# Weighted values of a cross-attention on 32-column strips of the TensorE array, in one group per batch

## The chip, the cores and the metric

The kernel runs on one core of a Trainium2 chip. The core has TensorE (matmul, rows PE for the multiplications and PEld for the loading of their stationary operand), VectorE (DVE), ScalarE (ACT), GpSimd (POOL) and SyncE (SP, which issues DMAs). The engines run beside each other and meet through semaphores only; each executes its own list of instructions in order. The metric is the device time of one execution in microseconds (us), as a median of several runs.

## The reference

For 64 batches of 128 tokens (width 128) the reference computes a gated cross-attention and then a mixture of experts:

```
x = x + tanh(g_xattn) * xattn(layernorm(x), ctx, ctx)    # 16 heads of 8, 77 context rows of width 64
x = x + tanh(g_ffn)   * ffn(layernorm(x))                # 8 experts, the 2 best per token, hidden 512

xattn: q = x@Wq + bq ; k = ctx@Wk + bk ; v = ctx@Wv + bv
       attn = softmax(q k^T / sqrt(8)) over the 77 context rows, for each head
       out = concat_heads(attn @ v) @ Wo + bo
```

The change touches `attn @ v` alone, the weighted values.

## The kernel before, in words

The first half of the execution (to some 450 us) is the attention, as a software pipeline over batches: `steps` calls a `step(k)` per engine, first unrolled, then in a hardware loop of 8 steps per turn, then unrolled again. In step k an engine works on batch k (query projection), k-1 (scores, maxima, exponentials), k-2 (weighted values), k-3 (output projection) and k-5 (router logits). The second half sorts tokens to experts and runs them; the change leaves its instructions alone.

Two units. The 16 heads of a batch are treated as two units x = 0 and 1 of 8 heads each. A unit's softmax weights `p` hold, for each head, 64 context rows and then, for all 8 heads, the 13 remaining ones. They are turned (transposed) by TensorE into `pair_ps`, 128 rows at a time, so that one block holds the 64 rows of two heads; ACT copies three blocks and DVE the fourth and the rest into `pt`.

Weighted values before. `weighted(x)` adds five float32 matmuls into the same 128x128 piece of `av_ps`: one with `v_rest` (13 rows of 8 heads, 104 partitions) and four with `v_pairs`, one for each pair of heads. The stationary operand of each is 128 columns wide, since all five write all 128 output rows: rows 0 to 63 are the sums of 8 heads x 8 values, rows 64 to 127 the sums of the weights, by columns of ones. `v_pairs` is therefore mostly zeros; it is a tile of 128 x 8192 elements that is set to zero once at the start and in which only small blocks are rewritten.

Order on TensorE in a step. First a part of the preparation of a later context group (four batches share one; `phase` = k mod 4): phase 0 turns context rows, phase 1 projects keys, phase 2 and 3 project values into `misc_ps`, L1021 to L1038. Then `scores` (L965, 12 matmuls on 32-row strips of the array), `turn_weights` of unit 1 of batch k-2 (L987 to L992), `weighted(0)` (L1003, L1007), the turning of normalized rows and attention output into `misc_ps` (L1056 to L1061), `less_maxima(0)` (L977: it subtracts the row maxima inside PSUM, after DVE has found them), `weighted(1)`, the projections (L1072 to L1078), `less_maxima(1)`, the turning back of the weighted sums (L1086), and `turn_weights` of unit 0 of batch k-1.

`misc_ps` is one PSUM buffer for the context part and for L1056 to L1061. Before L1056 overwrites it, `quad_read` waits for whoever reads the context part: ACT alone in phase 0 (`ctxT_sb`), DVE in phase 1 (`k_done`, L670), ACT and DVE in phase 2 (`v_odd_done`, L675) and DVE in phase 3 (`v_rest_done`, L680). On DVE these three stand behind `maxima(0)` (L653), which waits for the scores of the same step. ACT's `oT` copy (L567) follows the weighted sums, its `qst` (L571) the projections, and DVE's L709, L716, L722 follow those.

Of the kernel before, what the change touches and what calls it, by code (L numbers as in the profile page):

```python
# [9 lines left out]
ALU = mybir.AluOpType  # L10
# [4 lines left out]
DK = 8  # L15
EPS = 1e-5
HI = 64
# [9 lines left out]
def flamingo(nc, x, ctx_in, g_xattn, g_ffn, Wq, bq, Wk, bk, Wv, bv, Wo, bo, Wg, bg, W1, b1, W2, b2, out):  # L27
    B, T, D = x.shape
    KV, DC = ctx_in.shape[1:]
    CB = 4  # L30
# [5 lines left out]
    RR = HALF * RK  # L36
    HVALS = HALF * DK
    CH = 4
    SCALE = float(1.0 / (DK ** 0.5))

# [15 lines left out]
    with es:  # L56
# [5 lines left out]
        def sb(name, shape, dt=F32):  # L62
            return es.enter_context(nc.sbuf_tensor(name, shape, dt))
# [11 lines left out]
        headmask = sb("headmask", [128, CH])  # L75
        restmask = sb("restmask", [RR, HALF])
        wq = sb("wq", [D, D])
# [17 lines left out]
        km = sb("km", [128, 2, 2, CH, LK], F32R)  # L95
        v_pairs = sb("v_pairs", [128, 2, CB, HALF, 128])
        v_rest = sb("v_rest", [RR, 2, CB, 2, 128])
# [4 lines left out]
        oT = sb("oT", [128, 2 * T])  # L102
        rden = sb("rden", [T, 2, HALF])
        cc = sb("cc", [T, 2, D])
# [44 lines left out]
        def part(space, start, *dims):  # L149
            size = 1  # L150
            for d in dims:
                size *= d
            view = space[:, start:start + size]
            if len(dims) == 2:
                return view.rearrange("p (a b) -> p a b", b=dims[1])
            return view.rearrange("p (a b c) -> p a b c", b=dims[1], c=dims[2])

        late = v_pairs[:, :, :, :, :].rearrange("p u b j c -> p (u b j c)")
        O_XG = max(2 * BUNDLE + 2 * FC * TILE, PICKS * RB * 2 * D)
        O_YB = O_XG + 2 * SUB * (D + 1)  # L160
        O_NROW = O_YB + 2 * SUB * D
        wbuf = part(late, 0, 2, BUNDLE)
        hT = part(late, 2 * BUNDLE, 2, FC, TILE)
# [219 lines left out]
        def _(pool):  # L383
# [3 lines left out]
            def make(instruction):  # L387
# [13 lines left out]
            make(nc.gpsimd.affine_select(out=restmask[:, :], in_=restmask[:, :], compare_op=ALU.is_ge, fill=0.0,  # L401
                                         base=0, pattern=[[-RK, HALF]], channel_multiplier=1))
            make(nc.gpsimd.affine_select(out=restmask[:, :], in_=restmask[:, :], compare_op=ALU.is_ge, fill=0.0,
                                         base=RK - 1, pattern=[[RK, HALF]], channel_multiplier=-1))

# [221 lines left out]
        def _(dve):  # L627
# [7 lines left out]
            dve.wait_ge(masks_made, 5)  # L635
            pairs = v_pairs[:, :, :, :, :].rearrange("p u b j c -> p (u b j) c")
            nc.vector.memset(pairs[0:HI, :, HVALS:HVALS + DK], 1.0).then_inc(masks_made, 1)
            nc.vector.memset(pairs[HI:128, :, HVALS + DK:HVALS + 2 * DK], 1.0).then_inc(masks_made, 1)
            dve.wait_ge(const_made, 5)
# [4 lines left out]
            nc.vector.tensor_copy(  # L644
                v_rest[:, :, :, :, HVALS:128].rearrange("p u b x (h d) -> p (u b x) h d", d=DK),
                restmask[:, :].unsqueeze(1).unsqueeze(3).broadcast_to([RR, 2 * CB * 2, HALF, DK])).then_inc(masks_made, 1)

            def step(k, u, turn):
# [16 lines left out]
                if has_quad(k):  # L665
                    c, _, phase = quad(k, u, turn)
                    buf = 1 - u // CB
                    if phase == 1:
                        dve.wait_ge(kh_done, c + 1)
                        nc.vector.tensor_tensor(kst[:, buf, 1, :], misc_ps[:, 0:CB * KV], kst[:, buf, 0, :].bitcast(F32),  # L670
                                                ALU.subtract).then_inc(k_done, 1)
                    if phase == 2:
                        dve.wait_ge(v_pairs_ps, c + 1)
                        at(dve, av_done, 8 * c - 8)
                        nc.vector.tensor_copy(  # L675
                            v_pairs[HI:128, buf].rearrange("p b j c -> p (b j) c")[:, :, DK:2 * DK],
                            misc_ps[HI:128, :].rearrange("p (j c) -> p j c", c=2 * DK)[:, :, DK:2 * DK]).then_inc(v_odd_done, 1)
                    if phase == 3:
                        dve.wait_ge(v_rest_ps, c + 1)
                        nc.vector.tensor_tensor(  # L680
                            v_rest[:, buf, :, :, 0:HVALS].rearrange("p b x (h d) -> p (b x) h d", d=DK),
                            misc_ps[0:RR, :].rearrange("p (a h c) -> p a h c", h=HALF, c=DK),
                            restmask[:, :].unsqueeze(1).unsqueeze(3).broadcast_to([RR, 2 * CB, HALF, DK]),
                            ALU.mult).then_inc(v_rest_done, 1)
                if has(k, 2):
# [38 lines left out]
                if has(k, 2):  # L724
                    b = k - 2
                    back = av_ps[:, 2 * T:4 * T].rearrange("p (x s h d) -> p x s h d", x=2, s=2, d=DK)
                    dve.wait_ge(back_ps, b + 1)
                    nc.vector.reciprocal(rden[:, :, :], back[:, :, 1, :, 0]).then_inc(rden_done, 1)
                    dve.wait_ge(rden_done, b + 1)
                    at(dve, turn_ps, k)  # L730
                    nc.vector.tensor_tensor(
                        cc[:, u % 2, :].rearrange("p (x h d) -> p x h d", x=2, d=DK), back[:, :, 0],
                        rden[:, :, :].unsqueeze(3).broadcast_to([T, 2, HALF, DK]), ALU.mult).then_inc(cc_done, 1)
                if has(k, -2):
# [198 lines left out]
        def _(pe):  # L933
# [21 lines left out]
            def step(k, u, turn):  # L955
# [37 lines left out]

                def weighted(x):
                    b = k - 2
                    buf, j = half_of(u, 2)
                    if x == 0:
                        at(pe, cc_done, b)
                    pe.wait_ge(ptA_sb, 2 * b + (x + 1))
                    pe.wait_ge(ptB_sb, 2 * b + (x + 1))  # L1000
                    sums = av_ps[:, x * T:(x + 1) * T]
                    pairs = v_pairs[:, buf, j].rearrange("p j c -> p (j c)")
                    nc.tensor.matmul(sums, v_rest[:, buf, j, x, :], pt[0:RR, x, 4 * T:5 * T], start=True, stop=False)  # L1003
                    for c in range(CH):

                        first = x * CH * 128 + c * (128 - 2 * DK)
                        last = nc.tensor.matmul(sums, pairs[:, first:first + 128], pt[:, x, c * T:(c + 1) * T],  # L1007
                                                start=False, stop=(c == CH - 1))
                    last.then_inc(av_done, 1)

# [34 lines left out]
                if has(k, 2):  # L1045
                    turn_weights(k - 2, 1)
                    weighted(0)
                if has_turn(k):
# [16 lines left out]
                if has(k, 2):  # L1065
                    weighted(1)
                if has_turn(k):
# [95 lines left out]
```

## Time and profile before

| | us |
|---|---|
| median of 3 runs | 971.14 (969.33 to 971.93) |
| the profiled execution | 969.2 |
| its span, first to last instruction | 967.5 |
| matmul busy, whole span | 693.3 (72%) |
| VectorE busy, whole span | 647.5 (67%) |
| ScalarE / GpSimd busy | 392.0 (41%) / 502.6 (52%) |

The rows shown further down give for each group of instructions line, engine, operation and tile; a timeline row begins with the start and the length in us, merges equal neighbours (x8: eight of them), and ends in brackets with the idle time before it and what ended that. A float32 matmul of the program appears as two instructions on PE and two on PEld. Matmuls overlap in the pipeline, so the distance between starts, and not the length of one, tells what a matmul costs.

### The profile page before, as it was taken

The numbers are of one execution on the slowest core, as the hardware profiler recorded it, in microseconds if no ns is written. First come the engines' busy times: TensorE is split into PE (matmuls) and PEld (weight loads), VectorE is DVE, ScalarE is ACT, GpSimd is POOL, SyncE is SP. The second block draws the span as 40 slices with busy tenths as digits, with TensorE's granted clock in tenths as the row PEclk, the third lists the DMA queues.
The fourth block names the chain that finished last, engine by engine and source line by source line (L and its number), as shares of the span: only waits on it lengthen the run. The fifth ranks groups of instructions, "written<-read, shape, count | busy, mean of one in ns | idle before, by whom it ended". The sixth has DMA issues, their size and how long they took to land.

```text
span 967.5 us, 21927 instructions
## 1 busy us (share of the span) xinstructions
PE 693.3 (72%) x6162; PEld 647.6 (67%) x6162; DVE 647.5 (67%) x1944; ACT 392.0 (41%) x997; POOL 502.6 (52%) x626
## 2 busy tenths in 40 slices
PE   2799999999999999999300000002999999999900
PEld 1689899898989889898200000002999999999900
DVE  5788888888888888887662222225667666666658
ACT  1355555555555555555300000001555555555500
POOL 0555454555455454555127777774555555555510
PEclk9999999999999999999655555555999999999965
DMA  2000111110101166100001111111222222222269
GB/s 64 26 5 27 37 59 36 58 36 34 57 31 30 36 209 142 34 2 2 0 12 54 52 52 52 52 52 47 71 76 77 78 76 76 76 76 76 66 226 309
DMA packets 71586, 62.44 MB, mean 65 GB/s; under 512 B 16514, under 2 KB 65156, under 8 KB 71556
## 3 DMA queue, kind: packets, MB, share of 16 engines
q1 hardware_dynamic: 43680, 30.20, 10.8%
q0 software_dynamic: 8704, 17.91, 5.6%
q10 hardware_dynamic: 19172, 13.98, 4.6%
q8 instruction: 14, 0.23, 0.1%
q14 instruction: 16, 0.13, 0.0%
HBM read 30.46 MB, written 31.60 MB: 64 GB/s over the span
## 4 chain that ended last, share of the span: by engine, by line
PE 71%; issue 10%; POOL 8%; DVE 6%; DMA 2%; DVEq 1%; ACT 1%; POOLq 0%; SPq 0%
PE pair_ps L1132 13%; PE av_ps L1007 12%; POOL routed L476 8%; PE pair_ps L987 5%; PE s_ps L965 4%; PE s_ps L977 4%; PE s_ps L1122 4%; PE s_ps L1121 4%; PE s_ps L1123 4%; PE av_ps L1003 3%; PE misc_ps L1031 2%; PE misc_ps L1038 2%; PE misc_ps L1108 2%; PE misc_ps L1072 2%; PE misc_ps L1074 1%
## 5 line engine op out<-in xcount | busy, mean ns | idle before, releaser
L488 POOL DMA_INDIRECT expert_out<-v_pairs,row_now x144 | 142.2, 987 | 116.6 <-DVE v_pairs L901 93.6
L476 POOL DMA_INDIRECT routed<-v_pairs,slot_now x128 | 126.0, 984 | 68.4 <-issue 36.6
L1108 PE MATMUL misc_ps<-ident,v_pairs 128*128 128x128 f32 x144 | 28.3, 279 | 183.4 <-DMA v_pairs<-routed 182.4
L430 POOL TENSOR_TENSOR rstd<-var_eps,half_power 128x2 f32 (+1 forms) x69 | 48.3, 700 | 201.7 <-DVE var_eps L700 201.7
L613 ACT ACTIVATE v_pairs<-s_ps,v_pairs 128x256 f32<-128x256 f32 x288 | 112.8, 474 | 75.3 <-PE s_ps L1123 75.3
L1108 PEld LDWEIGHTS misc_ps<-ident,v_pairs 128*128 128x128 f32 x144 | 18.3, 144 | 184.7 <-issue 184.7
L1132 PE MATMUL pair_ps<-v_pairs 128*128 128x128 f32 x1152 | 140.1, 275 | 0.0
L1007 PE MATMUL av_ps<-pt,v_pairs 128*128 128x128 f32 x1024 | 135.2, 275 | 0.0
L1132 PEld LDWEIGHTS pair_ps<-v_pairs 128*128 128x128 f32 x1152 | 134.8, 192 | 0.1
L1007 PEld LDWEIGHTS av_ps<-pt,v_pairs 128*128 128x128 f32 x1024 | 124.5, 191 | 0.0
L653 DVE TENSOR_REDUCE mx<-s_ps 128x8 fp32r<-128x616 f32 x128 | 102.2, 798 | 25.3 <-PE s_ps L965 23.3
L604 ACT ACTIVATE xgT<-misc_ps 128x256 fp32r<-128x256 f32 x72 | 27.6, 383 | 222.8 <-PE misc_ps L1108 222.8
L845 DVE TENSOR_SCALAR v_pairs<-xs,rstd,shift 128x256 f32 (+1 forms) x64 | 26.6, 415 | 118.4 <-DMA routed<-v_pairs,slot_now 118.3
L1121 PE MATMUL s_ps<-xgT,w_now 128*128 128x256 f32 x288 | 88.1, 306 | 0.0
L532 ACT ACTIVATE pt<-pair_ps 128x384 f32<-128x384 f32 x128 | 63.3, 494 | 60.5 <-PE pair_ps L987 58.6
L705 DVE SCALAR_TENSOR_TENSOR shift<-moments,rstd 128x2 f32 (+1 forms) x69 | 69.3, 1004 | 22.7 <-POOL rstd L430 22.7
L1122 PE MATMUL s_ps<-xgT,w_low_now 128*128 128x256 f32 x288 | 82.0, 285 | 0.0
L1123 PE MATMUL s_ps<-xgT_low,w_now 128*128 128x256 f32 x288 | 81.9, 284 | 0.0
L438 POOL TENSOR_TENSOR km<-kst,headmask 128x616 fp32r<-128x616 f32 x64 | 78.0, 1218 | 0.0
L524 ACT ACTIVATE p<-s_ps 128x512 f32<-128x512 f32 x128 | 76.2, 595 | 0.7 <-PE s_ps L977 0.7
L560 ACT ACTIVATE tT<-misc_ps 128x384 f32<-128x384 f32 (+2 forms) x69 | 32.2, 467 | 87.2 <-PE misc_ps L1061 79.8
L987 PE MATMUL pair_ps<-ident,p 128*128 128x128 f32 x384 | 66.8, 283 | 0.5 <-ACT pt L532 0.5
(153 smaller groups left out, 1700.4 us busy)
## 6 DMA issues: line engine op xcount, KB each, us to landing
routed<-empty ACTq DMA_DIRECT2D x12, 774.0 KB, 4.6
v_pairs<-routed SPq DMA_DIRECT2D x72, 129.0 KB, 2.1
v_pairs<-expert_out SPq DMA_DIRECT2D x16, 512.0 KB, 5.7
xs<-in_x SPq DMA_DIRECT2D x8, 512.0 KB, 3.8
arena<-in_L_ffn_W SPq DMA_DIRECT2D x2, 2048.0 KB, 10.9
out_x<-xs ACTq DMA_DIRECT2D x16, 256.0 KB, 5.9
expert_out<-v_pairs,row_now POOLq DMA_INDIRECT x144
arena<-in_L_ffn_W SPq DMA_DIRECT2D x4, 512.0 KB, 6.6
```

Of the source, the lines that this page charges most:

```text
L438: nc.gpsimd.tensor_tensor(km[:, u % 2, :, :, 0:KV], kst[:, place_, :, j * KV:(j + 1) * KV].bitcast(F32).unsqueeze(2).broadcast_to([128, 2, ...
L476: nc.gpsimd.indirect_dma_start(out=routed, out_offset=bass.IndirectOffsetOnAxis(ap=slot_now[:, u, c:c + 1], axis=0), in_=nrow[:, u, c, :], ...
L488: nc.gpsimd.indirect_dma_start(out=expert_out, out_offset=bass.IndirectOffsetOnAxis(ap=row_now[:, u, s_:s_ + 1], axis=0), in_=yb[:, u, s_, ...
L524: nc.scalar.activation(p[:, x, 0:HALF * HI].rearrange("q (t r k) -> q t r k", t=2, k=HI), scores[:, :, :, 0:HI], ACT.Exp, scale=SCALE)
L613: nc.scalar.activation(hT[:, v, c, :], st_ps[:, v, c // 2, (c % 2) * TILE:(c % 2 + 1) * TILE], ACT.Gelu_apprx_tanh, bias=wbuf[:, v, O_B1 + ...
L653: nc.vector.tensor_reduce(mx[:, x, :], s_ps[:, 2 * x:2 * x + 2, 0:CH * LK].rearrange("q t (r k) -> q t r k", k=LK)[:, :, :, 0:KV], AX.X, A ...
L987: last = nc.tensor.transpose(pair_ps[:, 0, c * T:(c + 1) * T], p[:, x, c * T:(c + 1) * T], ident[:, :])
L1007: last = nc.tensor.matmul(sums, pairs[:, first:first + 128], pt[:, x, c * T:(c + 1) * T], start=False, stop=(c == CH - 1))
L1121: nc.tensor.matmul(dst, high, xgT[:, v, :], start=True, stop=False)
L1122: nc.tensor.matmul(dst, low, xgT[:, v, :], start=False, stop=False)
L1123: last = nc.tensor.matmul(dst, high, xgT_low[:, v, :], start=False, stop=True)
L1132: last = nc.tensor.matmul(pair_ps[:, u, s_ * D:(s_ + 1) * D], hT[:, u, c, s_ * 128:(s_ + 1) * 128], wbuf[:, u, O_W2 + c * D:O_W2 + (c + 1) ...
```

## The change

`v_pairs` becomes 32 columns wide per pair of heads: 16 columns of values of two heads and 16 of ones. Each of the four pair matmuls of a unit now writes only its own 32 output rows, `av_ps[c * 32:(c + 1) * 32]`, that is, it uses one 32-column strip of the array. The output rows are ordered by pairs of heads; `v_rest`, its mask, the reciprocals and the scaled output follow that order. Both units stand in one `weighted()`: first the two matmuls with `v_rest` over all 128 columns, then eight on strips. The call for unit 0 that stood ahead of L1056 is gone; the whole group stands where `weighted(1)` stood, behind `less_maxima(0)`. The late stage's buffers, which lay in `v_pairs`, get a tile of their own name (`late`) of the size that they need, and `v_pairs` is a part of it.

```diff
-        v_pairs = sb("v_pairs", [128, 2, CB, HALF, 128])
+        late = sb("late", [128, O_NROW + ROWS_DEEP * 2 * (D + 1)])
+        v_pairs = late[:, 0:2 * CB * HALF * CT].rearrange("p (u b j c) -> p u b j c", u=2, b=CB, j=HALF)
...
-                def weighted(x):
+                def weighted():
                     b = k - 2
                     buf, j = half_of(u, 2)
-                    if x == 0:
-                        at(pe, cc_done, b)
-                    pe.wait_ge(ptA_sb, 2 * b + (x + 1))
-                    pe.wait_ge(ptB_sb, 2 * b + (x + 1))
-                    sums = av_ps[:, x * T:(x + 1) * T]
-                    pairs = v_pairs[:, buf, j].rearrange("p j c -> p (j c)")
-                    nc.tensor.matmul(sums, v_rest[:, buf, j, x, :], pt[0:RR, x, 4 * T:5 * T], start=True, stop=False)
-                    for c in range(CH):
-
-                        first = x * CH * 128 + c * (128 - 2 * DK)
-                        last = nc.tensor.matmul(sums, pairs[:, first:first + 128], pt[:, x, c * T:(c + 1) * T],
-                                                start=False, stop=(c == CH - 1))
-                    last.then_inc(av_done, 1)
+                    at(pe, cc_done, b)
+                    pe.wait_ge(ptA_sb, 2 * b + 2)
+                    pe.wait_ge(ptB_sb, 2 * b + 2)
+                    for x in range(2):
+                        nc.tensor.matmul(av_ps[:, x * T:(x + 1) * T], v_rest[:, buf, j, x, :],
+                                         pt[0:RR, x, 4 * T:5 * T], start=(x == 0), stop=False, skip_group_check=True)
+                    for x in range(2):
+                        for c in range(CH):
+                            last = nc.tensor.matmul(av_ps[c * CT:(c + 1) * CT, x * T:(x + 1) * T],
+                                                    v_pairs[:, buf, j, x * CH + c, :], pt[:, x, c * T:(c + 1) * T],
+                                                    start=False, stop=True, skip_group_check=True)
+                    last.then_inc(av_done, 2)
...
                 if has(k, 2):
                     turn_weights(k - 2, 1)
-                    weighted(0)
...
                 if has(k, 2):
-                    weighted(1)
+                    weighted()
```

On TensorE, in a step of phase 3 inside the loop (`mx` are the row maxima, `xn` and `cc` the rows turned into `misc_ps`; the bracket names the semaphores waited for), the order before is:

```order
L992 MATMUL pair_ps<-ident,p 104x128
L1003 MATMUL av_ps<-pt,v_rest 128x128 [waits ptB_sb,ptA_sb,cc_done]
L1007 MATMUL av_ps<-pt,v_pairs 128x128 x4
L1054 REGISTER_ALU [waits v_rest_done]
L1056 MATMUL misc_ps<-ident,xn 128x128 [waits xn_done]
L1059 MATMUL misc_ps<-ident,cc 128x128 [waits cc_done]
L1061 MATMUL misc_ps<-ident,xn 128x128
L973 REGISTER_ALU
L977 MATMUL s_ps<-mx,neg_ident 128x312 [waits max_done]
L977 MATMUL s_ps<-mx,neg_ident 128x312
L1003 MATMUL av_ps<-pt,v_rest 128x128 [waits ptB_sb,ptA_sb]
L1007 MATMUL av_ps<-pt,v_pairs 128x128 x4
```

And in the same step of the changed kernel:

```order
L994 MATMUL pair_ps<-ident,p 104x128
L1054 REGISTER_ALU [waits v_rest_done]
L1056 MATMUL misc_ps<-ident,xn 128x128 [waits xn_done]
L1059 MATMUL misc_ps<-ident,cc 128x128 [waits cc_done]
L1061 MATMUL misc_ps<-ident,xn 128x128
L975 REGISTER_ALU
L979 MATMUL s_ps<-mx,neg_ident 128x312 [waits max_done]
L979 MATMUL s_ps<-mx,neg_ident 128x312
L1003 MATMUL av_ps<-pt,v_rest 128x128 [waits ptB_sb,ptA_sb,cc_done]
L1003 MATMUL av_ps<-pt,v_rest 128x128
L1007 MATMUL av_ps<-pt,late 32x128 x8
L1072 MATMUL misc_ps<-tT,wq 128x128 [waits turn_sb]
```

The wait for `v_rest_done` now follows the turned weights directly, with no weighted values ahead of it. On DVE, in the same step of the kernel before, the work that this wait is for stands here:

```order
L653 TENSOR_REDUCE mx<-s_ps 128x8 [waits less_done]
L680 TENSOR_TENSOR v_rest<-misc_ps,restmask 104x8x64 [waits v_rest_ps]
L661 COPY pt<-pair_ps 128x256 [waits av_done,ptB_ps]
L688 REGISTER_ALU
L690 BN_AGGR moments<-stats 128x2 [waits stats1_done]
```

In the changed kernel the same place of DVE reads:

```order
L655 TENSOR_REDUCE mx<-s_ps 128x8 [waits less_done]
L682 TENSOR_TENSOR v_rest<-misc_ps,restmask 104x32x16 [waits v_rest_ps]
L663 COPY pt<-pair_ps 128x256 [waits av_done,ptB_ps]
L690 REGISTER_ALU
L692 BN_AGGR moments<-stats 128x2 [waits stats1_done]
```

Nothing has moved on DVE; only line numbers and the shape of L680's operands differ.

## Rows read from the trace of the kernel before

**Rows 1.** Page, 40 slices of the span: matmul busy share, granted clock, in tenths.

```profile
PE   2799999999999999999300000002999999999900
PEclk9999999999999999999655555555999999999965
```

**Rows 2.** Busy time by engine, 48 to 450 us: PE, PEld, DVE, ACT, POOL; granted clock.

```profile
48.00:450.00 402.00, 399.67 (x3701) 362.26 (x3700) 333.80 (x962) 225.15 (x579) 210.36 (x300) 1.00 0.17 50
```

**Rows 3.** Groups by line and shape, whole span: busy us, mean ns of one.

```profile
L1007 PE MATMUL av_ps<-pt,v_pairs 128*128 128x128 f32 x1024 | 135.2, 275 | 0.0
L1007 PEld LDWEIGHTS av_ps<-pt,v_pairs 128*128 128x128 f32 x1024 | 124.5, 191 | 0.0
L965 PE MATMUL s_ps<-km,qst 32*128 32x312 f32 x768 | 45.5, 339 | 0.8 <-ACT p L526 0.8
```

**Rows 4.** Timeline of a phase 3 step, TensorE's weight loads and DVE's context part.

```profile
205.81 0.91 PEld L1038 LDWEIGHTS misc_ps<-wv,ctx_rest 65*104 65x104 f32 x8 [0.23 <-DVE logits L722]
...
206.86 0.45 PEld L965 LDWEIGHTS s_ps<-km,qst 32*128 32x128 f32 x12
...
207.50 0.31 PEld L987 LDWEIGHTS pair_ps<-ident,p 128*128 128x128 f32 x3 [0.19 <-issue]
...
207.99 0.30 PEld L1003 LDWEIGHTS av_ps<-pt,v_rest 104*128 104x128 f32 x2
...
208.22 0.97 PEld L1007 LDWEIGHTS av_ps<-pt,v_pairs 128*128 128x128 f32 x8
...
208.40 0.68 DVE L680 TENSOR_TENSOR v_rest<-misc_ps,restmask 104x512 f32<-104x512 f32 x1
...
209.21 0.14 PEld L1056 LDWEIGHTS misc_ps<-ident,xn 128*128 128x128 f32 x1
...
209.49 0.30 PEld L977 LDWEIGHTS s_ps<-mx,neg_ident 128*128 128x128 f32 x2
...
209.74 0.32 PEld L1003 LDWEIGHTS av_ps<-pt,v_rest 104*128 104x128 f32 x2
...
210.87 0.30 PEld L1072 LDWEIGHTS misc_ps<-tT,wq 128*128 128x128 f32 x2
```

**Rows 5.** Timeline of the phase 0 step behind it.

```profile
214.16 0.80 DVE L653 TENSOR_REDUCE mx<-s_ps 128x8 fp32r<-128x616 f32 x1
...
214.87 0.41 DVE L661 COPY pt<-pair_ps 128x256 f32<-128x256 f32 x1
...
215.89 0.30 PEld L977 LDWEIGHTS s_ps<-mx,neg_ident 128*128 128x128 f32 x2
...
216.14 0.32 PEld L1003 LDWEIGHTS av_ps<-pt,v_rest 104*128 104x128 f32 x2
...
216.84 1.04 DVE L705 SCALAR_TENSOR_TENSOR shift<-moments,rstd 128x2 f32 x1 [0.30 <-POOL rstd L430]
...
217.28 0.30 PEld L1072 LDWEIGHTS misc_ps<-tT,wq 128*128 128x128 f32 x2
...
218.56 0.35 DVE L709 SCALAR_TENSOR_TENSOR qst<-misc_ps,bq_col,qst 128x128 fp32r<-128x128 f32 x1 [0.67 <-ACT qst L571]
```

**Rows 6.** Timeline, DVE's context part and L1056 in phases 2 and 1.

```profile
201.53 0.43 DVE L675 COPY v_pairs<-misc_ps 64x256 f32<-64x256 f32 x1
...
202.19 0.14 PEld L1056 LDWEIGHTS misc_ps<-ident,xn 128*128 128x128 f32 x1
...
221.66 0.47 DVE L670 TENSOR_TENSOR kst<-misc_ps,kst 128x308 fp32r<-128x308 f32 x1
...
222.25 0.14 PEld L1056 LDWEIGHTS misc_ps<-ident,xn 128*128 128x128 f32 x1
```

**Rows 7.** Timeline of the start: DVE's zeros, ACT's table, TensorE's first work.

```profile
3.99 6.88 DVE L632 MEMSET v_pairs<- 128x8192 f32 x1 [1.66 <-issue]
...
6.89 1.28 ACT L540 ACT_TABLE_LOAD   x1 [6.89 <-issue]
...
15.71 0.55 PEld L1021 LDWEIGHTS misc_ps<-ident,ctx_rows 77*65 77x65 f32 x4 [15.71 <-issue]
```

More of the change, by code:

```diff
@@ L36, in flamingo @@
     RR = HALF * RK
-    HVALS = HALF * DK
     CH = 4
+    PAIR = 2 * DK
+    CT = 2 * PAIR
     SCALE = float(1.0 / (DK ** 0.5))
@@ L75, in flamingo @@
         headmask = sb("headmask", [128, CH])
-        restmask = sb("restmask", [RR, HALF])
+        restmask = sb("restmask", [RR, HALF * DK])
         wq = sb("wq", [D, D])
@@ L102, in flamingo @@
         oT = sb("oT", [128, 2 * T])
-        rden = sb("rden", [T, 2, HALF])
+        rden = sb("rden", [T, HALF, 2])
         cc = sb("cc", [T, 2, D])
@@ L156, in part @@
             return view.rearrange("p (a b c) -> p a b c", b=dims[1], c=dims[2])
-        late = v_pairs[:, :, :, :, :].rearrange("p u b j c -> p (u b j c)")
         O_XG = max(2 * BUNDLE + 2 * FC * TILE, PICKS * RB * 2 * D)
@@ L401, in _ @@
             make(nc.gpsimd.affine_select(out=restmask[:, :], in_=restmask[:, :], compare_op=ALU.is_ge, fill=0.0,
-                                         base=0, pattern=[[-RK, HALF]], channel_multiplier=1))
+                                         base=0, pattern=[[-RK, HALF], [0, DK]], channel_multiplier=1))
             make(nc.gpsimd.affine_select(out=restmask[:, :], in_=restmask[:, :], compare_op=ALU.is_ge, fill=0.0,
-                                         base=RK - 1, pattern=[[RK, HALF]], channel_multiplier=-1))
+                                         base=RK - 1, pattern=[[RK, HALF], [0, DK]], channel_multiplier=-1))
             def routing_consts(k):
@@ L635, in _ @@
             dve.wait_ge(masks_made, 5)
-            pairs = v_pairs[:, :, :, :, :].rearrange("p u b j c -> p (u b j) c")
-            nc.vector.memset(pairs[0:HI, :, HVALS:HVALS + DK], 1.0).then_inc(masks_made, 1)
-            nc.vector.memset(pairs[HI:128, :, HVALS + DK:HVALS + 2 * DK], 1.0).then_inc(masks_made, 1)
+            pairs = v_pairs.rearrange("p u b j c -> p (u b j) c")
+            nc.vector.memset(pairs[0:HI, :, PAIR:PAIR + DK], 1.0).then_inc(masks_made, 1)
+            nc.vector.memset(pairs[HI:128, :, PAIR + DK:CT], 1.0).then_inc(masks_made, 1)
             dve.wait_ge(const_made, 5)
@@ L644, in _ @@
             nc.vector.tensor_copy(
-                v_rest[:, :, :, :, HVALS:128].rearrange("p u b x (h d) -> p (u b x) h d", d=DK),
-                restmask[:, :].unsqueeze(1).unsqueeze(3).broadcast_to([RR, 2 * CB * 2, HALF, DK])).then_inc(masks_made, 1)
+                v_rest[:, :, :, :, :].rearrange("p u b x (c s d) -> p (u b x) c s d", s=2, d=PAIR)[:, :, :, 1],
+                restmask[:, :].rearrange("p (c d) -> p c d", d=PAIR).unsqueeze(1).broadcast_to(
+                    [RR, 2 * CB * 2, CH, PAIR])).then_inc(masks_made, 1)
             def step(k, u, turn):
@@ L680, in step @@
                         nc.vector.tensor_tensor(
[L681 to L684, printed above, removed]
+                            v_rest[:, buf].rearrange("p b x (c s d) -> p (b x) c s d", s=2, d=PAIR)[:, :, :, 0],
+                            misc_ps[0:RR, :].rearrange("p (a c d) -> p a c d", c=CH, d=PAIR),
+                            restmask[:, :].rearrange("p (c d) -> p c d", d=PAIR).unsqueeze(1).broadcast_to(
+                                [RR, 2 * CB, CH, PAIR]), ALU.mult).then_inc(v_rest_done, 1)
                 if has(k, 2):
@@ L725, in step @@
                     b = k - 2
-                    back = av_ps[:, 2 * T:4 * T].rearrange("p (x s h d) -> p x s h d", x=2, s=2, d=DK)
+                    back = av_ps[:, 2 * T:4 * T].rearrange("p (j s h d) -> p j s h d", j=HALF, s=2, d=DK)
                     dve.wait_ge(back_ps, b + 1)
@@ L731, in step @@
                     nc.vector.tensor_tensor(
-                        cc[:, u % 2, :].rearrange("p (x h d) -> p x h d", x=2, d=DK), back[:, :, 0],
-                        rden[:, :, :].unsqueeze(3).broadcast_to([T, 2, HALF, DK]), ALU.mult).then_inc(cc_done, 1)
+                        cc[:, u % 2, :].rearrange("p (j h d) -> p j h d", j=HALF, d=DK), back[:, :, 0],
+                        rden[:, :, :].unsqueeze(3).broadcast_to([T, HALF, 2, DK]), ALU.mult).then_inc(cc_done, 1)
                 if has(k, -2):
```

## The prediction

> **What bounds the kernel now.** Read the page's slices first: TensorE is busy for nine tenths or more in two stretches, at the full level of its clock, and nearly idle between them [rows 1]. The change touches the first stretch only, the attention. Then take the busy times from 48 to 450 us: TensorE 399.67 of 402.00 us, DVE 333.80, the others far below [rows 2]. TensorE is the bound, with DVE at 83% as the next. Since matmuls overlap, "busy" would hide small gaps, so the third view is the timeline of single steps [rows 4, 5], in which the starts of weight loads follow each other without a hole. The last question there is which TensorE instructions start just when another engine has finished. There are such: in the phase 3 step DVE's L680 ends at 208.40 + 0.68 = 209.08, and L1056 starts at 209.21 [rows 4]; in phase 1 L670 ends at 222.13 and L1056 starts at 222.25 [rows 6]. In three of four steps the weighted values of unit 0 therefore lie beside DVE's context part: they fill a time in which TensorE could not go on anyway.
>
> **What one pair matmul costs.** 64 batches x 8 pair matmuls are 512, and the trace has 1024 multiplications and 1024 weight loads [rows 3]: each float32 matmul is two instructions, in a row, on the same columns. Eight of them occupy 0.97 us from the first weight load to the last one's end [rows 4], and one load takes 0.19 [rows 3], so they start (0.97 - 0.19) / 7 = 0.11 us apart. A unit of 10 instructions goes from 209.74 to 210.87, that is 1.13 us [rows 4].
>
> **The group on strips.** No row shows column strips; the nearest are the scores, on row strips. Their 12 matmuls of 312 columns last from 206.86 to the next full-width load at 207.50, 0.64 us [rows 4]. Two full-width matmuls of 312 columns (L977) take 209.74 - 209.49 = 0.25, so 12 in file would take 1.5 us: strips do run beside each other, four at a time, three rounds of 0.125, 0.38 in all. But the scores go strip by strip, 0 1 2 3, with one instruction each. The pair matmuls go 0 0 1 1 2 2 3 3, since each is two instructions on one strip. If a second one cannot start before the first has left its strip, and nothing behind it starts earlier, then the second half of one matmul runs beside the first half of the next, and no more: 8 matmuls take 8 + 1 = 9 times 0.11, 0.99 us, where they took 16 x 0.11 = 1.76. That is the value I take. The bounds are 4 x 0.11 = 0.44 (all four strips always full) and 1.76 (no overlap).
>
> The array must also change from full width to strips and back. For the scores this shows twice. 0.64 - 0.38 = 0.26 us are lost on the way through. Ahead of them, the eight L1038 loads end at 206.72 and the first score load starts at 206.86, while in a full-width run the next load begins 0.08 before the last one's end (0.19 long, 0.11 apart); L1038's loads are shorter, for them I take 0.06, so 0.20 more. Together 0.46 is the upper bound; the lower is 0, if a change between full width and column strips needs no emptying. A load of 32 columns should expose less than one of 128, so I take 0.35.
>
> The Trainium skill, in "TensorEngine Tiling (Array Packing)", section Theoretical Speedup, gives up to four times for a dimension of 32 or less. "TensorE: Matmul & The Clock Gate", Part 3, says that matmuls start and end strictly in program order, and gives 2.38 times for three column strips. By the first the eight would take an estimated 0.44 us, and the kernel the 956 of rival 1; by the 2.38 an estimated 0.74, and the kernel some 974; by the strict order with two instructions per matmul 0.99, the forecast. The four-at-a-time scores bear out overlap; no run here shows how a float32 pair behaves.
>
> **The sum of the moved block.** Behind `less_maxima(0)` stood 1.13 us. Now stand the two rest matmuls (4 x 0.11 = 0.45), the change of width (0.35) and the pairs (0.99): 1.79, or +0.66. All behind it (projections, ACT's qst, DVE's L709 to L722, the next context part, the next scores) starts that much later.
>
> **What the place ahead of L1056 gives back.** Without `weighted(0)` the turned weights end at 207.99 [rows 4], 1.13 after the scores' start, and L1056 could start there. It waits for DVE:
> - Phase 3: L680 stands behind maxima(0), which follows the scores. L1056 stays at 209.21. Gain 0.
> - Phase 1: the same with L670. Only the about 0.05 by which TensorE was late anyway. Gain 0.
> - Phase 2: L675 ends at 201.96; with the 0.13 of phase 3 between the two, L1056 can start at 202.09 instead of 202.19 [rows 6]. Gain 0.10.
> - Phase 0: ACT alone is waited for, early. L977 waits for maxima(0), which ends at 214.96; it starts at about 215.01 instead of 215.89. Its two take 0.25, and the group then waits for the copy that ends at 215.28: 215.33 instead of 216.14 [rows 5]. Gain 0.81.
>
> So in steps of phase 1 to 3 the group costs +0.66, less 0.10 in phase 2; in phase 0 and in the last six steps, which have no context part, 0.66 - 0.81 = -0.15. The weighted group occurs in steps 2 to 65: 58 with a context part (14 of phase 1, 15 each of 2 and 3, 14 of phase 0) and 6 without. 44 x 0.66 = 29.0, less 15 x 0.10 = 1.5, less 20 x 0.15 = 3.0: +24.5 us.
>
> **Start.** DVE zeroes 8192 columns in 6.88 us, and TensorE's first instruction follows DVE's list at 15.71 [rows 7]. 2048 columns take a quarter, 1.72; -5.16 us. ACT's table is there at 8.17, before the new start at 10.55, so I count all of it; if another load is late, it is as little as 0.
>
> **At nothing.** The reciprocals, the scaled output and the context product on DVE read and write as many elements as before. They lie beside TensorE's wait or behind `logits`; uncovered, a tenth more on L680's 0.68 would be 0.07 in each phase 3 step, 1 us in all. The masks on POOL grow from 8 to 64 columns, beside the zeros.
>
> **Sum.** 24.5 - 5.2 = +19.3. On the profiled execution (969.2; its span is 967.5) that is 988.5; the median of the runs is 971.1, 1.9 above the profiled one, so 990.
>
> **Rivals.**
> 1. *Four strips always full* (faster). For it: the scores' rounds. Against it: the doubled instructions. The group is 0.45 + 0.35 + 0.44 = 1.24, +0.11. Phases 1 to 3: 44 x 0.11 - 1.5 = 3.3. Otherwise 0.11 - 0.81 = -0.70, of which DVE allows 0.66, since L709, at 218.56, cannot come before L705's end at 217.88 and a little [rows 5]: 20 x 0.66 = 13.2. With the start 3.3 - 13.2 - 5.2 = -15.1: 956. It is faster than before as soon as the pairs take under about 0.69 at my price of the change of width.
> 2. *No emptying* between the widths, pairs as forecast (0.99): 0.35 less in 64 steps, 19.3 - 22.4 = -3.1: 968.
> 3. *The strips don't run at once.* For it: only row strips are seen, each with its own partitions, while four column strips read all 128. Then 16 x 0.11 = 1.76, +1.43: 44 x 1.43 - 1.5 + 20 x 0.62 = 73.8, less 5.2: +68.6, 1040.
> 4. *The clock falls* in the new waits of about 1 us per step. Against it: it stood at full level through the stretch [rows 2], and fell to half only where TensorE was idle for slices [rows 1]. At half, the matmul part of a step of nearly 7 us takes up to twice as long: over 1,200.
>
> **How the numbers follow.** Forecast 0.53; rival 1 0.15; rival 2 0.10; rival 3 0.14; rival 4 0.02; 0.06 for mixtures, two thirds of them slower. The forecast's own range follows from the change of width: at 0.20 it is 64 x 0.15 = 9.6 less, 980; at 0.46, 7.0 more, 997. The whole range goes down past rival 1 to 953 and up to 1003, and leaves out rivals 3 and 4. About 0.3% (968.2 to 974.1) is what a measurement can tell from no change. Faster: rival 1, half of rival 2 and a third of the mixtures, 0.22; the same: the other half of rival 2 less a little, 0.04; slower 0.74.
>
> **What would show it.** In the profile after: TensorE's first instruction near 10.5 us; L1056 in phase 3 about 2.35 us behind the scores' start as before, with an idle time of about 1 us ahead of it that names DVE's context part; eight pair matmuls (16 instructions) in about 1 us, each strip's second starting with the next strip's first; some 0.2 us of gap ahead of the first strip's and of the first projection's load; steps of phase 1 to 3 longer by 0.6, of phase 0 slightly shorter. Wrong would be: 16 instructions in under 0.7 us, no gap at the change of width, or L1056 earlier than the end of DVE's context part.

## The result and the profile after

The changed kernel takes 958.38 us (median of 4 runs, 956.29 to 958.95) against 971.07 of the kernel before beside it: ratio 0.9868 [0.9847, 0.9888]. It is 1.3% faster where 2% slower was forecast. The profiled execution takes 958.66, its span is 956.9; before, 969.2 and 967.5.

The page of the changed kernel: busy share and granted clock in 40 slices, to be held against [rows 1].

```profile
PE   3988989888888889899100000004999999999900
PEclk9999999999999999999555555556999999999965
```

TensorE in the attention has fallen from nine tenths throughout to eight and nine: there are holes now. The busy times of a stretch of the attention, columns as in [rows 2], and a short stretch of it at the lower level of the clock:

```profile
48.00:440.00 392.00, 348.28 (x3642) 278.96 (x3641) 330.57 (x943) 223.10 (x568) 206.80 (x293) 1.00 0.17 51
...
378.40:381.60 3.20, 3.20 (x26) 2.56 (x25) 2.14 (x5) 1.39 (x4) 2.33 (x3) 0.50 0.00 0
```

The weight loads fell most: PEld 278.96 of 392 us, where [rows 2] has 362.26 of 402. The pair matmuls by form, for [rows 3]:

```profile
L1007 PE MATMUL av_ps<-pt,late 128*32 128x128 f32 x1024 | 41.9, 282 | 0.0
L1007 PEld LDWEIGHTS av_ps<-pt,late 128*32 128x32 f32 x1024 | 24.5, 110 | 8.0 <-issue 0.5
```

There are still 1024, one still lasts 282 ns, but together they cover 41.9 us instead of 135.2: they overlap. A phase 3 step shows all that the forecast spoke of, for [rows 4]:

```profile
200.80 0.45 PEld L967 LDWEIGHTS s_ps<-km,qst 32*128 32x128 f32 x12
...
202.35 0.68 DVE L682 TENSOR_TENSOR v_rest<-misc_ps,restmask 104x512 f32<-104x512 f32 x1
...
203.16 0.14 PEld L1056 LDWEIGHTS misc_ps<-ident,xn 128*128 128x128 f32 x1 [1.20 <-issue]
203.16 0.32 PE L1056 MATMUL misc_ps<-ident,xn 128*128 128x128 f32 x1 [0.95 <-DVE v_rest L682]
...
203.68 0.55 PEld L1003 LDWEIGHTS av_ps<-pt,v_rest 104*128 104x128 f32 x4
...
204.34 0.38 PEld L1007 LDWEIGHTS av_ps<-pt,late 128*32 128x32 f32 x16
...
204.92 0.30 PEld L1072 LDWEIGHTS misc_ps<-tT,wq 128*128 128x128 f32 x2 [0.20 <-issue]
```

L1056 still starts 2.36 into the step (before: 2.35), now with nothing to do ahead of it. The block behind L979 takes 204.92 - 203.68 = 1.24 us, where the forecast had 1.79. In the phase 0 step behind it, for [rows 5], DVE sets the end of the step, and L711 follows L707 at once:

```profile
207.36 0.45 PEld L967 LDWEIGHTS s_ps<-km,qst 32*128 32x128 f32 x12
...
209.04 0.30 PEld L979 LDWEIGHTS s_ps<-mx,neg_ident 128*128 128x128 f32 x2 [0.18 <-DVE mx L655]
...
210.65 0.30 PEld L1072 LDWEIGHTS misc_ps<-tT,wq 128*128 128x128 f32 x2 [0.20 <-issue]
210.87 1.05 DVE L707 SCALAR_TENSOR_TENSOR shift<-moments,rstd 128x2 f32 x1 [0.30 <-POOL rstd L431]
211.93 0.35 DVE L711 SCALAR_TENSOR_TENSOR qst<-misc_ps,bq_col,qst 128x128 fp32r<-128x128 f32 x1
```

From scores to scores, in us, beside what the forecast and its rival 1 gave:

| step | before | after | difference | forecast | rival 1 |
|---|---|---|---|---|---|
| phase 0 | 6.62 | 5.96 | -0.66 | -0.15 | -0.66 |
| phase 1 | 7.08 to 7.20 | 7.37 to 7.48 | +0.28 | +0.66 | +0.11 |
| phase 2 | 6.99 | 7.10 | +0.11 | +0.56 | +0.01 |
| phase 3 | 6.46 | 6.56 | +0.10 | +0.66 | +0.11 |
| last steps, no context part | 6.16 | 5.47 | -0.69 | -0.15 | -0.66 |

The rest of the gain lies in the start, for [rows 7]: TensorE begins 6.4 us earlier.

```profile
2.71 1.76 DVE L633 MEMSET late<- 128x2048 f32 x1 [0.38 <-issue]
...
9.31 0.55 PEld L1022 LDWEIGHTS misc_ps<-ident,ctx_rows 77*65 77x65 f32 x4 [9.31 <-issue]
```

The last turning back of weighted sums (L1086) starts at 454.56 (before: 464.99), 10.4 earlier; what follows takes 502 us in both. So the whole difference is made in the attention.

### The profile page after: what moved, and what is told of

The parts are those of the page before. It is cut to its first block, busy times and chain, and to the rows that moved or that the text cites. A ratio compares the mean times of both kernels' runs of the same rounds, so it can differ in the third digit from the quotient of the medians.

```text
span 956.9 us, 21863 instructions
## 1 busy us (share of the span) xinstructions
PE 647.0 (68%) x6162; PEld 565.0 (59%) x6162; DVE 645.4 (67%) x1944; ACT 394.3 (41%) x997; POOL 503.5 (53%) x626
## 4 chain that ended last, share of the span: by engine, by line
PE 56%; issue 16%; DVE 13%; POOL 9%; DMA 2%; DVEq 2%; ACT 1%; POOLq 0%; SPq 0%
PE pair_ps L1132 13%; POOL routed L477 8%; PE s_ps L967 4%; PE s_ps L1121 4%; PE s_ps L1123 4%; PE s_ps L1122 4%; PE s_ps L979 4%; PE av_ps L1007 3%; PE av_ps L1003 3%; PE misc_ps L1072 2%; PE pair_ps L989 2%; PE misc_ps L1032 2%; PE misc_ps L1039 2%; DVE xs L929 2%; PE misc_ps L1108 2%
## 5 line engine op out<-in xcount | busy, mean ns | idle before, releaser
L489 POOL DMA_INDIRECT expert_out<-late,row_now x144 | 142.2, 988 | 117.0 <-DVE late L903 94.0
L477 POOL DMA_INDIRECT routed<-late,slot_now x128 | 126.0, 984 | 68.4 <-issue 35.7
L1108 PE MATMUL misc_ps<-ident,late 128*128 128x128 f32 x144 | 28.3, 279 | 183.4 <-DMA late<-routed 182.4
L614 ACT ACTIVATE late<-s_ps,late 128x256 f32<-128x256 f32 x288 | 113.0, 475 | 75.7 <-PE s_ps L1123 75.7
L1132 PE MATMUL pair_ps<-late 128*128 128x128 f32 x1152 | 140.0, 275 | 0.0
L1132 PEld LDWEIGHTS pair_ps<-late 128*128 128x128 f32 x1152 | 134.8, 192 | 0.1
L1108 PEld LDWEIGHTS misc_ps<-ident,late 128*128 128x128 f32 x144 | 18.5, 145 | 184.6 <-issue 184.6
L847 DVE TENSOR_SCALAR late<-xs,rstd,shift 128x256 f32 (+1 forms) x64 | 26.6, 416 | 117.7 <-DMA routed<-late,slot_now 117.7
L707 DVE SCALAR_TENSOR_TENSOR shift<-moments,rstd 128x2 f32 (+1 forms) x69 | 69.4, 1005 | 22.7 <-POOL rstd L431 22.7
L979 PE MATMUL s_ps<-mx,neg_ident 128*128 128x312 f32 x256 | 67.3, 345 | 0.0
L890 DVE CAST w_now<-arena 128x512 fp32r x72 | 36.8, 511 | 44.3 <-PE s_ps L1123 26.0
```

The lines of the kernel that those rows point to most:

```text
L477: nc.gpsimd.indirect_dma_start(out=routed, out_offset=bass.IndirectOffsetOnAxis(ap=slot_now[:, u, c:c + 1], axis=0), in_=nrow[:, u, c, :], ...
L489: nc.gpsimd.indirect_dma_start(out=expert_out, out_offset=bass.IndirectOffsetOnAxis(ap=row_now[:, u, s_:s_ + 1], axis=0), in_=yb[:, u, s_, ...
L614: nc.scalar.activation(hT[:, v, c, :], st_ps[:, v, c // 2, (c % 2) * TILE:(c % 2 + 1) * TILE], ACT.Gelu_apprx_tanh, bias=wbuf[:, v, O_B1 + ...
L979: last = nc.tensor.matmul(s_ps[:, 2 * x + t, 0:CH * LK], neg_ident[:, :], mx[:, x, t * CH:(t + 1) * CH].unsqueeze(2).broadcast_to([T, CH, ...
L1132: last = nc.tensor.matmul(pair_ps[:, u, s_ * D:(s_ + 1) * D], hT[:, u, c, s_ * 128:(s_ + 1) * 128], wbuf[:, u, O_W2 + c * D:O_W2 + (c + 1) ...
```

## The experiments

Ratios are to the kernel before, with their 95% intervals. Theory A is the forecast's: what waits for a busy strip holds up all that stands behind it in the program. The changed kernel's 0.58 us, from its first strip load to the projection's, already speak against it, unless the two halves of one float32 matmul are an exception; the first experiment therefore tests A in this milder form, with whole matmuls. Theory B is rival 1's: each strip works off its own instructions. The first four kernels and the last two ran on one chip, the others on a second; the kernel before, run beside each of them, took 969.3 to 970.9 us.

**The order on the strips.** In the changed kernel, the two loops are exchanged, so that four instructions in a row are on one strip:

```diff
-                    for x in range(2):
-                        for c in range(CH):
+                    for c in range(CH):
+                        for x in range(2):
```

> The eight strip matmuls in the order of strips 0 0 1 1 2 2 3 3 (loop over strips outside, units inside) instead of 0 1 2 3 0 1 2 3. Nothing else differs. Theory A: strips overlap only if neighbours in the program's order of matmuls lie on different strips, and the two halves of a float32 matmul are not what follows each other on a strip; then a strip that is busy holds up all behind it, the 16 instructions take about 9 x 0.11 = 0.99 us instead of 0.44, and the kernel 64 x 0.55 = 35 us more where TensorE is the bound, about 985 to 993. Theory B: each strip has a queue of its own and the order in the program does not matter: 0.44 us for the 16, and 958 as the changed kernel.

Measured: 959.23 us (958.48 to 961.44), 0.9899 [0.9883, 0.9916], within 0.3% of the changed kernel's ratio. Its steps are as long, to 0.05 us. A phase 2 step:

```profile
197.13 0.40 PEld L1007 LDWEIGHTS av_ps<-pt,late 128*32 128x32 f32 x16
197.73 0.30 PEld L1072 LDWEIGHTS misc_ps<-tT,wq 128*128 128x128 f32 x2 [0.20 <-issue]
```

The 16 loads take 0.40, with four in a row on one strip as with two. Under A as recorded for this run it would be 0.99 us; if the halves count too, four rounds on strip 0 and three more for each further strip are 13 rounds, 1.4 us. Nor do the multiplications start in the program's order, as the first 0.06 us show (stretch, its length, PE's busy time in the strip matmuls, how many of them run, the clock, DMA):

```profile
197.13:197.19 0.06, 0.06 (x4) 1.00 0.00 0
```

Four have started, though the first four of the program all lie on strip 0, where they follow each other 0.11 us apart: others have overtaken them. Theory A falls.

**The move alone.** The kernel before with full-width matmuls, both units behind the subtraction:

```diff
-                    turn_weights(k - 2, 1)
-                    weighted(0)
...
+                    weighted(0)
                     weighted(1)
```

> The kernel before with only the move: full-width matmuls, both units in one group behind the first subtraction of maxima; zeros, tiles and widths as before. Theory of the prediction: L1056 still waits for VectorE's context part in three of four steps, so the moved 1.13 us are paid in full there (44 x 1.1 less 15 x 0.1), and in the other 20 steps 1.1 less 0.81: about +53, 1020 to 1028. Rival: the wait ahead of L1056 is the weighted values' own doing and goes with them; then the move costs nothing, about 971.

Measured: 1026.3 us (1023.72 to 1028.19), 1.0582 [1.0562, 1.0603]. In its phase 1 step (scores at 214.82) L1055 is the turning of `xn`:

```profile
216.65 0.46 DVE L670 TENSOR_TENSOR kst<-misc_ps,kst 128x308 fp32r<-128x308 f32 x1
...
217.24 0.14 PEld L1055 LDWEIGHTS misc_ps<-ident,xn 128*128 128x128 f32 x1 [1.26 <-issue]
...
217.76 0.32 PEld L1003 LDWEIGHTS av_ps<-pt,v_rest 104*128 104x128 f32 x2
...
220.02 0.30 PEld L1072 LDWEIGHTS misc_ps<-tT,wq 128*128 128x128 f32 x2
```

TensorE waits 1.26 us for DVE's context part and then does the 1.13 us of unit 0 on top. The place costs some 57 us (the kernel before took 969.31 beside it); the strips have to earn that back first.

**The strips in the old places.** The changed kernel with `weighted(x)` again: one matmul with `v_rest` and four on strips, unit 0 ahead of L1056, unit 1 behind the subtraction:

```diff
                     turn_weights(k - 2, 1)
+                    weighted(0)
...
-                    weighted()
+                    weighted(1)
```

> The changed kernel's strips, zeros and tiles, but unit 0 ahead of L1056 and unit 1 behind the first subtraction, as in the kernel before: two groups of (rest matmul, change of width, four strip matmuls, change back). Theory: unit 0's group (0.22 + 0.34 + 0.22 = 0.78 us) lies in the about 1.2 us in which TensorE waits for VectorE, so the second change of width is free there, and behind the subtraction stand 0.78 instead of 1.22; VectorE's L707 (ends about 5.15 us into the step, the qst step now at 5.38) allows 0.2 of it in 44 steps; phase 0 about equal: 958 - 9 = 949, from 944 to 954. Rival: the second change of width counts in full in every step, 64 x 0.34 = 22 less what the shorter second group gives: 970 or more.

Measured: 940.71 us (939.67 to 942.27), 0.9701 [0.9685, 0.9717]; 18 us better than the changed kernel, but 8 below the value expected. One phase 3 step (L1006 are its strip matmuls):

```profile
193.42 0.45 PEld L967 LDWEIGHTS s_ps<-km,qst 32*128 32x128 f32 x12
...
194.97 0.68 DVE L682 TENSOR_TENSOR v_rest<-misc_ps,restmask 104x512 f32<-104x512 f32 x1
194.98 0.16 PEld L1006 LDWEIGHTS av_ps<-pt,late 128*32 128x32 f32 x8
195.78 0.14 PEld L1056 LDWEIGHTS misc_ps<-ident,xn 128*128 128x128 f32 x1 [0.64 <-issue]
...
197.53 1.05 DVE L707 SCALAR_TENSOR_TENSOR shift<-moments,rstd 128x2 f32 x1 [0.30 <-POOL rstd L431]
198.51 0.34 DVE L711 SCALAR_TENSOR_TENSOR qst<-misc_ps,bq_col,qst 128x128 fp32r<-128x128 f32 x1
...
199.66 0.45 PEld L967 LDWEIGHTS s_ps<-km,qst 32*128 32x128 f32 x12
```

Unit 0 lies in the wait again, which still shows 0.64 us of idle time. L711 starts 5.09 into the step, before L707's recorded end: two DVE instructions overlap a little, which the expectation had not allowed for, and the steps of phases 1 to 3 get 0.27 to 0.34 shorter instead of 0.2. The clock's rise in the start also came earlier in this profile (31.9 us, against 37.0 in the changed kernel), and it has no stretch at the lower level in the attention.

**The zeros as before.** The changed kernel with the work of the old memset added on DVE:

```diff
+    unused = sb("unused", [128, 3072])
...
+            for n in range(2):
+                at(dve, spare, n)
+                nc.vector.memset(unused[:, :], 0.0).then_inc(spare, 1)
```

> The changed kernel with 6144 more columns of zeros written by VectorE at the start, into an unused tile and in two instructions, so that it zeroes as many as the kernel before. Theory: the start's part of the gain is these zeros; TensorE's first instruction goes from 9.31 to about 15.2 us and the kernel gets 4.5 to 6 us slower, about 963 to 964. Rival: the earlier start is lost again in slow first matmuls (the clock rose at 36.99 us in the changed kernel and 37.2 in the one before, though its first instruction came 6.4 us earlier): then less, 1 to 4 us, about 960 to 962.

Measured: 964.72 us (962.23 to 969.12), 0.9949 [0.9932, 0.9966], that is 6.3 above the changed kernel and 5.5 above the kernel with the loops exchanged, which ran beside it.

```profile
8.39 2.62 DVE L638 MEMSET unused<- 128x3072 f32 x1 [0.71 <-DVE unused L638]
...
15.84 0.55 PEld L1027 LDWEIGHTS misc_ps<-ident,ctx_rows 77*65 77x65 f32 x4 [15.84 <-issue]
```

The second of the two added memsets ends at 11.0, and TensorE's first instruction is back at 15.84. The start is worth about the time by which it moves; the median lies a little over the 963 to 964 expected. The profiled execution is the slowest of eight (962.23 to 969.12) and has three stretches of 3.4 us at the clock's lower level, so its rows hold for the start alone.

**DVE's context part first.** In the changed kernel `maxima(0)` moves behind the context part, so that L1056 is released earlier:

```diff
-                if has(k, 1):
-                    maxima(0)
                 if has_quad(k):
...
+                if has(k, 1):
+                    maxima(0)
```

> The changed kernel with one edit on VectorE: the context part (L672, L677 or L682) ahead of the first maxima instead of behind them. Theory: what eats the gain in phases 1 to 3 is that L1056 waits for this part, which stands behind the maxima and so behind the scores; VectorE is idle ahead of the maxima, so the part fits there, L1056 starts about 1.15 us into a step instead of 2.35 and the first subtraction at about 1.7 instead of 2.6. Steps of phase 2 and 3 get 0.8 shorter, of phase 1 less, since VectorE is late there anyway: 44 steps x about 0.7 = 31, about 922 to 935. Rival: something else holds L1056 or takes over at once (the normalized rows from GpSimd, the maxima themselves): under 10 us, 948 to 958.

Measured: 930.55 us (930.28 to 931.0), 0.9585 [0.9569, 0.9601]; 28 us less by one move on DVE. Its phase 3 step (L680 is the context part):

```profile
189.11 0.45 PEld L967 LDWEIGHTS s_ps<-km,qst 32*128 32x128 f32 x12
189.22 0.69 DVE L680 TENSOR_TENSOR v_rest<-misc_ps,restmask 104x512 f32<-104x512 f32 x1
...
190.25 0.14 PEld L1056 LDWEIGHTS misc_ps<-ident,xn 128*128 128x128 f32 x1
...
194.85 0.45 PEld L967 LDWEIGHTS s_ps<-km,qst 32*128 32x128 f32 x12
```

L1056 starts 1.14 into the step instead of 2.36, and the step takes 5.74 instead of 6.56. The same edit in the kernel before is the control, since there the wait was filled:

> The same edit on VectorE in the kernel before. Theory: there unit 0's weighted values cover the wait and TensorE is the bound; only the about 0.1 us by which L1056 was late in phases 1 to 3 can go: 44 x 0.1 = 4, about 964 to 968. Rival: the order on VectorE is worth tens of microseconds by itself and has nothing to do with the move: 940 to 950.

Measured: 968.4 us (966.42 to 971.15), 0.9973 [0.9959, 0.9988]: 2.5 below the 970.88 of the kernel before beside it, 0.4 above the range expected, and far from the rival's tens of microseconds. With both the old places and the context part first:

> Strips in the old two places and VectorE's context part ahead of the first maxima. Theory: unit 0's group now delays L1056 by its 0.78 us, and the group behind the subtraction is 0.44 shorter, so the projections come at about the same time as in the changed kernel with this edit: within 5 us of that run, 922 to 935. Rival: with the wait gone the second change of width (0.34 us) is on TensorE's path in full: 64 x 0.34 = 22 above that run.

Measured: 927.36 us (925.8 to 928.16), 0.9553 [0.9537, 0.9569], the fastest of all; the second change of width does not show here. TensorE is now busy for 98% of the stretch and DVE for 90%; columns as above:

```profile
48.00:400.00 352.00, 344.48 (x3539) 269.03 (x3540) 317.49 (x918) 209.94 (x550) 199.61 (x284) 1.00 0.19 57
```

**One more change of width.** The changed kernel with the strip loop inside the first loop: `v_rest` of unit 0, its four strips, `v_rest` of unit 1, its four.

```diff
                     for x in range(2):
                         nc.tensor.matmul(av_ps[:, x * T:(x + 1) * T], v_rest[:, buf, j, x, :],
...
-                    for x in range(2):
                         for c in range(CH):
```

> The changed kernel with the group in another order: rest and strips of unit 0, then rest and strips of unit 1, so that the array changes from full width to strips and back twice in a step instead of once, at the same place and with the same instructions. Theory: a change to strips and back costs 0.34 us of TensorE's time, 64 x 0.34 = 22 us: 978 to 982. Rival: it empties nothing that isn't empty anyway, and the gaps seen in the trace belong to the first load of a group: 958 to 962.

Measured: 977.44 us (973.75 to 978.11), 1.0068 [1.0051, 1.0085], 19.1 above the changed kernel and 0.6 under the range expected.

```profile
201.08 0.32 PEld L1003 LDWEIGHTS av_ps<-pt,v_rest 104*128 104x128 f32 x2
201.53 0.16 PEld L1006 LDWEIGHTS av_ps<-pt,late 128*32 128x32 f32 x8
201.88 0.30 PEld L1003 LDWEIGHTS av_ps<-pt,v_rest 104*128 104x128 f32 x2 [0.20 <-issue]
202.30 0.16 PEld L1006 LDWEIGHTS av_ps<-pt,late 128*32 128x32 f32 x8
202.66 0.30 PEld L1071 LDWEIGHTS misc_ps<-tT,wq 128*128 128x128 f32 x2 [0.20 <-issue]
```

The same 20 instructions take 1.58 instead of 1.24 us: a change to strips and back costs 0.34. Over 64 steps that is 22 us, of which 19 arrive: steps get 0.31 to 0.33 longer, but 0.15 in phase 1, where a DVE copy that takes 0.60 us in the changed kernel takes 0.41 (see phase 1 below).

**Fewer strips.** All eight matmuls on two strips, and on one:

```diff
-                            last = nc.tensor.matmul(av_ps[c * CT:(c + 1) * CT, x * T:(x + 1) * T],
+                            last = nc.tensor.matmul(av_ps[(c % 2) * CT:(c % 2 + 1) * CT, x * T:(x + 1) * T],
```

(on one: `av_ps[0:CT, ...]`).

> The changed kernel with its eight strip matmuls on strips 0 and 1 alone (pairs 2 and 3 are added into the rows of pairs 0 and 1, so the weighted values are not the reference's). Theory, after the strip order made no difference: each strip works through its own instructions at 0.109 us each, beside the others; the longest strip sets the time. Here 8 instructions per strip, 0.87 us instead of 0.44: 64 x 0.44 = 28 us more where TensorE is the bound, 983 to 989. Rival: the overlap has nothing to do with the strips (the narrow matmuls are just short): 958.

> The same with all eight on strip 0 (all pairs added into the rows of pair 0, so not the reference's values). Theory: 16 instructions in file at 0.109 us, 1.75 us instead of 0.44: 64 x 1.31 = 84 more, 1036 to 1045. Rival: 958, or as with two strips.

Measured: 981.62 us on two strips, 1.0124 [1.0094, 1.0153], 1.4 under the range expected, and 1036.53 on one, 1.069 [1.0645, 1.0736]. The loads on two:

```profile
204.75 0.80 PEld L1007 LDWEIGHTS av_ps<-pt,late 128*32 128x32 f32 x16
205.75 0.30 PEld L1072 LDWEIGHTS misc_ps<-tT,wq 128*128 128x128 f32 x2 [0.20 <-issue]
```

And on one:

```profile
208.17 1.67 PEld L1007 LDWEIGHTS av_ps<-pt,late 128*32 128x32 f32 x16
210.04 0.30 PEld L1072 LDWEIGHTS misc_ps<-tT,wq 128*128 128x128 f32 x2 [0.20 <-issue]
```

From the first strip load to the projection: 0.58 on four strips (4 instructions on each), 1.00 on two (8), 1.87 on one (16). Each further instruction on the fullest strip costs 0.105 to 0.109 us, and what the other strips do adds nothing to that. (A strip and its output rows go together, so a wait for the one cannot be told from a wait for the other here.) The kernel with two strips stays under its range mostly for the reason that the one before it did: steps get 0.42 longer, but 0.18 in phase 1. How many multiplications run at once is seen in short stretches of the changed kernel; the columns are the stretch, its length, PE's busy time in L1007's matmuls, in brackets how many of them fall into it, the clock, and DMA:

```profile
204.30:204.42 0.12, 0.07 (x4) 1.00 0.00 0
204.42:204.53 0.11, 0.11 (x8) 1.00 0.00 0
204.53:204.64 0.11, 0.11 (x12) 1.00 0.00 0
204.64:204.75 0.11, 0.11 (x16) 1.00 0.00 0
```

Four more join in each 0.11 us; on one strip it is one more in each, so that the third such stretch has

```profile
208.38:208.49 0.11, 0.11 (x3) 1.00 1.15 349
```

## Why the prediction was wrong, and where it was right

**The step that failed** is the price of the strips: "If a second one cannot start before the first has left its strip, and nothing behind it starts earlier, then … 8 matmuls take 8 + 1 = 9 times 0.11, 0.99 us". A second half does wait for its own strip, but what stands behind it on other strips does not wait: the order is irrelevant, and only the fullest strip counts. 16 instructions on four strips take 4 x 0.109 = 0.44 us, the lower bound of the forecast. The term was too large by 0.55. In the 44 steps of phases 1 to 3 that is 24.2 us. In the other 20 DVE allows 0.51 of it (from -0.15 to -0.66), 10.2. The forecast of 990 less 34.4 is 956, rival 1's time; measured 958.4. That it comes so near is in part luck, since errors in both directions follow below: the profiled executions differ by 10.5 us, where rival 1 has 15.1.

The Trainium skill says both. "TensorE: Matmul & The Clock Gate", Part 3, has matmuls start and end strictly in program order. Across column strips these runs disagree: with four instructions in a row on one strip, four multiplications have started after 0.06 us, where the strict order allows one, and the time is 959.2 against 958.4 with two in a row. The Trainium skill's "TensorEngine Tiling (Array Packing)", Tiling Modes, says that tiles operate independently, and here the runs agree (16 instructions take the time of 4). The scores in the forecast's own rows ran four at a time, but with one instruction per strip in a row they could not decide between the two; the forecast took the strict side without a row for it.

**The change of width** (0.35, picked between bounds of 0 and 0.46) was right: 0.34 in the trace and 19 us for a second one. The same section of the Trainium skill's "TensorEngine Tiling (Array Packing)" says that a change of mode drains the array; the trace agrees, with 0.20 us ahead of the first strip load and about as much ahead of L1072.

**The wait for DVE** was right: L1056 stays where it was in phases 2 and 3 (2.33 and 2.36 into the step, before and after) and comes no earlier in phase 1, now behind 0.95 us of waiting for L682, and full-width matmuls at the new place cost 57 us. This is where the strips' gain went. Eight pairs fell from 1.76 to 0.44 us, 84 us over 64 steps, and 12.7 arrive. The move spends about 57, the change of width 22 (DVE's chain hides part of either), and the start gives 6. Once the wait is shortened, 28 more arrive (930.55), while the same edit gives 2.5 where weighted values fill the wait. The 0.10 that the forecast gave back in phase 2 did not come: 0.23 lie between the end of DVE's copy and L1056 in both kernels (before: 201.53 + 0.43 = 201.96 to 202.19 [rows 6]), not the 0.13 taken from phase 3. In 15 steps that is 1.5 us.

**Phase 0 and the last steps** came out as rival 1 had them: DVE's chain ends them, -0.66 and -0.69 against its -0.66. The forecast's -0.15 was too small only by the price of the strips.

**Phase 1** was mis-sized by rival 1, too: +0.28 instead of +0.11. L1056 starts 2.49 into the step, 0.19 later than before, because on DVE the copy of turned context rows ahead of `maxima(0)` takes 0.60 instead of 0.42. First before, then after (POOL's addition and DVE's copy):

```profile
219.53 0.46 POOL L463 TENSOR_TENSOR xs<-xs,bo_rows 128x128 f32 x1
...
220.33 0.42 DVE L755 COPY ctx_pairs<-ctxT 65x512 f32<-65x512 f32 x1
```

```profile
213.56 0.46 POOL L464 TENSOR_TENSOR xs<-xs,bo_rows 128x128 f32 x1
213.70 0.60 DVE L757 COPY ctx_pairs<-ctxT 65x512 f32<-65x512 f32 x1
```

Before, POOL had ended when the copy began; now they run side by side, as the step has become shorter at its end. All twelve profiles bear this out. Leave out the first two copies of each, which lie in the start. In six kernels the addition has always ended, and all 84 copies take 0.41 to 0.42. In the other six it still runs, and 82 of 84 copies take 0.45 to 0.72 and end 0.28 us behind it; in the other two the copy began 0.02 behind the addition and took 0.41, and the addition grew instead (0.75 for 0.46 in the kernel with strips in the old places). The kernel with one more change of width and those with fewer strips belong to the first six, and L1056 is back at 2.30 to 2.42 there, as in the kernel before. No run moved the addition alone.

**The start** gave 6.4 us instead of 5.16, since the 1.28 us by which the memset began late [rows 7] shrank too (1.66 to 0.38). Not all of it arrives: the first weighted matmul is only 3.7 us earlier (39.19 to 35.51), since the clock rose at the same time in both (37.2 and 37.0 us). That it rose no earlier is the chance of this pair: in the eight profiles in which TensorE begins at 9.3 us it rose at 30.5 to 37.0, in the four in which it begins at 15.7 or 15.8 at 37.2 to 43.2.

**The clock** (rival 4) fell once in the profile after, for 3.4 us. The step there takes 8.93 instead of 7.48 us, 1.5 us in all, far from the rival's price.

In sum: -3.7 up to the first weighted matmul, then 14 x 0.28 + 15 x 0.11 + 15 x 0.10 - 14 x 0.66 - 6 x 0.69 = -6.3, and +1.5 for the clock give -8.5 of the 10.4. The other 2 us lie outside the loop, whose steps are those of the table. About 1 is in the step of the first weighted group (4.16 us from its first matmul to the next scores instead of 5.03), which the sum counts as longer; most of the rest is in the unrolled steps, where phase 2, for one, became 0.13 shorter instead of 0.11 longer. Why they differ from the loop stays open.

## What to carry to other kernels

Matmuls on column strips cost here what the fullest strip costs, whatever their order; count instructions per strip, and add one change of width per group. Before work is moved out of a place, look for the wait that it fills: strips left in their old places (940.7) beat strips in one group (958.4) although they change the width twice. When an engine has become faster, look for the wait that is now bare: one move on DVE gave 28 us more, and 2.5 without the change.

## What the runs showed of the hardware

- The two halves of a float32 matmul bind only their own strip, and 16 such instructions take 4 x 0.109 us on four strips, 8 x 0.109 on two (0.42 more) and 16 x 0.109 on one (1.29 more).
- Multiplications on different column strips do not start in the program's order: with four in a row on each strip, four had started after 0.06 us.
- The granted clock fell to half (1.2 GHz) for 3.4 us in the middle of the changed kernel's attention, where TensorE stands idle for some 1.2 us in three of four steps, and three times in the kernel with the zeros as before. With the same holes it stayed at full level in the profiles of the exchanged loops and of the move alone, as in the kernel before, without holes; the cause stays open.
- A DVE copy of 65 x 512 took 0.41 us where an addition on GpSimd had ended; where it still ran, the copy ended 0.28 us behind it (0.45 to 0.72 us in all).
- The clock's rise in the start lay between 30.5 and 43.2 us in the twelve profiles: at 30.5 to 37.0 where TensorE's first instruction stands at 9.3 us, at 37.2 to 43.2 where it stands at 15.7 or 15.8.
